# Layer 1 of a two-layer decoder: self rows a step earlier, context rows a step later, weight splits and biases moved

## What was changed

In layer 1, a double of self rows is normed and transposed in the CROSS half of odd steps (after the first three doubles, in steps -1, 0 and 1), a step ahead of before; its low part is made by VectorE in the next SELF half. Context rows are transposed in even steps. All weight pieces but the first two are split behind step -1; the first two low parts are made behind the statistics of the first pair. GpSimd's constants and TensorE's bias products move into the end of layer 0, and the folding of the biases to VectorE's start.

```diff
@@ layer 0, GpSimd and TensorE
+        w_att.set_constants(nc, pool)
         sum_heads(Pair(NP - 1, (NP - 1) % 2, (NP - 1) // 2), 1)
...
         weigh(Pair(NP - 1, (NP - 1) % 2, (NP - 1) // 2), 7)
+        w_att.multiply_biases(nc, pe, T[:, 0])
@@ AttentionWeights (set_constants: the seven GpSimd operations moved here as they were)
+    def multiply_biases(self, nc, pe, out):
+        pe.wait_ge(self.loaded, 16 * len(self.loads))
+        for at_col, raw, n, blocks in ((0, self.qkv, 0, 3 * G), (16, self.cq, 1, G)):
+            for m in range(blocks):
+                for kt in range(G):
+                    last = nc.tensor.matmul(out[:, at_col + m:at_col + m + 1], raw[:, kt, m * P:(m + 1) * P],
+                                            self.lnb[:, n, kt:kt + 1], start=(kt == 0), stop=(kt == G - 1))
+        last.then_inc(self.multiplied, 1)
@@ layer 1, the order of steps
-        yield CROSS, SELF, i - 2, i - 3, i + 3, i, i - 1
+        yield CROSS, SELF, i - 2, i - 3, None, i, i - 1
...
-        return [0, 1, 2] if i == FIRST else [i + 3] if pair(i + 3) is not None else []
+        if i < 2:
+            return [2 * i + 2, 2 * i + 3]
+        return [i + 4] if pair(i + 4) is not None else []
     def self_double(i):
-        d = 0 if i == FIRST else (i + 2) // 2 if i % 2 == 0 else None
+        d = i + 1 if i < 2 else (i + 3) // 2 if i % 2 == 1 else None
...
     def ctx_double(i):
-        return (i + 1) // 2 if i % 2 == 1 and (i + 1) // 2 < ND else None
+        return i // 2 if i % 2 == 0 and 0 <= i // 2 < ND else None
@@ ScalarE, behind the steps
             if i == -1:
-                split(2, 3)
+                split(2, 7)
...
-            if i == 0:
-                split(3, 7)
@@ VectorE
-        split(0, 2)
+        dve.wait_ge(w.multiplied, 1)
+        (folding of the biases, moved here from behind step -1)
...
             if i == -1:
-                split(2, 3)
+                split(2, 7)
             if i == 0:
-                split(3, 7)
...
+            if p == 0 and not o.cross:
+                split(0, 2)
...
+            if not a.cross and i > 1 and self_double(i - 1) is not None:
+                self_low(self_double(i - 1))
...
+            if a.cross and i < 1 and self_double(i) is not None:
+                self_low(self_double(i))
@@ TensorE
             if i == -1:
-                pe.wait_ge(s_lo, 3)
+                pe.wait_ge(s_lo, 2)
...
-                pe.wait_ge(s_lo, 7)
-                pe.wait_ge(s_bof, 2)
...
+                if i == 1:
+                    pe.wait_ge(s_bof, 2)
...
-                if i == FIRST:
-                    pe.wait_ge(o.done["hl"], 1)
             if a.cross and ctx_double(i) is not None:
                 d = ctx_double(i)
+                if self_double(i) is not None:
+                    pe.wait_ge(o.done["hl"], self_double(i) + 1)
```

More of the change, by code:

```diff
@@ L747, in __init__ @@
         self.m_self = sb("m_self", [P, S], F32)
+        self.ident = sb("ident1", [P, P], F32)
+        self.mask8 = sb("mask8", [P, 8], F32)
+        self.ma_self = sb("ma_self", [P, S], F32)
+        self.neghalf = sb("neghalf1", [P, 1], F32)
+        self.const, self.multiplied = sem("const1_set"), sem("bias_product")
         self.loaded = sem("w1_loaded")
@@ L760, in load, with set_constants @@
             sp.dma_start(dst, src, allow_slow_non_contiguous=True).then_inc(self.loaded, 16)
+    def set_constants(self, nc, pool):
+        ident, mask8, s_const = self.ident, self.mask8, self.const
+        nc.gpsimd.memset(ident[:], 0.0).then_inc(s_const, 1)
+        nc.gpsimd.memset(mask8[:], 1.0).then_inc(s_const, 1)
+        nc.gpsimd.memset(self.neghalf[:], -0.5).then_inc(s_const, 1)
+        pool.wait_ge(s_const, 3)
+        nc.gpsimd.affine_select(out=ident[:], in_=ident[:], compare_op=ALU.not_equal, fill=1.0, base=0,
+                                pattern=[[-1, P]], channel_multiplier=1).then_inc(s_const, 1)
+        nc.gpsimd.affine_select(out=mask8[:], in_=mask8[:], compare_op=ALU.is_ge, fill=0.0, base=0,
+                                pattern=[[-HD, 8]], channel_multiplier=1).then_inc(s_const, 1)
+        pool.wait_ge(s_const, 5)
+        nc.gpsimd.affine_select(out=mask8[:], in_=mask8[:], compare_op=ALU.is_ge, fill=0.0, base=HD - 1,
+                                pattern=[[HD, 8]], channel_multiplier=-1).then_inc(s_const, 1)
+        pool.wait_ge(self.loaded, 16 * len(self.loads))
+        nc.gpsimd.tensor_scalar(self.ma_self[:], self.m_self[:], 1e4, -1e4, ALU.mult, ALU.add).then_inc(s_const, 1)
+    def multiply_biases(self, nc, pe, out):
[6 more added lines that the diff above has]
+        last.then_inc(self.multiplied, 1)
 class MlpWeights:
@@ L829, in layer1_attentions @@
     pieces += [(w.kv[:], wkv_hi[:], wkv_lo[:], None), (w.co[:], wco_hi[:], wco_lo[:], None)]
-    ident = sb("ident1", [P, P], F32)
-    mask8 = sb("mask8", [P, 8], F32)
+    ident, mask8, ma_self, neghalf, s_const = w.ident, w.mask8, w.ma_self, w.neghalf, w.const
     mask2 = sb("mask2", [P, 2], F32)
-    ma_self = sb("ma_self", [P, S], F32)
     m_cross = sb("m_cross", [P, S], F32)
@@ L838, in layer1_attentions @@
     ctxl = sb("ctx_low", [P, 2, G, 2 * TOK], F32R)
-    neghalf = sb("neghalf1", [P, 1], F32)
     SP = psum[:, 0:4]
@@ L844, in layer1_attentions @@
     YV = Y[:, 0:NH * (HD + 1)].rearrange("p (h c) -> p h c", c=HD + 1)
-    s_const, s_hi, s_lo = sem("const1_set"), sem("w1_high"), sem("w1_low")
-    s_b, s_bf, s_vz0 = sem("bias_product"), sem("bias_folded"), sem("vz_zeroed")
+    s_hi, s_lo = sem("w1_high"), sem("w1_low")
+    s_bf, s_vz0 = sem("bias_folded"), sem("vz_zeroed")
     s_bo, s_bof = sem("value_bias_product"), sem("value_bias_folded")
@@ L873, in norm_pairs, with self_doubles @@
             return [i - 2] if pair(i - 2) is not None else []
-        return [0, 1, 2] if i == FIRST else [i + 3] if pair(i + 3) is not None else []
+        if i < 2:
+            return [2 * i + 2, 2 * i + 3]
+        return [i + 4] if pair(i + 4) is not None else []
     def self_double(i):
-        d = 0 if i == FIRST else (i + 2) // 2 if i % 2 == 0 else None
-        return d if d is not None and 0 <= d < ND else None
+        d = i + 1 if i < 2 else (i + 3) // 2 if i % 2 == 1 else None
+        return d if d is not None and d < ND else None
+    def self_doubles(i):
+        return count(i + 2 if i < 2 else (i + 5) // 2, ND)
     def ctx_double(i):
-        return (i + 1) // 2 if i % 2 == 1 and (i + 1) // 2 < ND else None
+        return i // 2 if i % 2 == 0 and 0 <= i // 2 < ND else None
     def qk_parts(i):
@@ L921, in _ @@
     def _(pool):
[L922 to L935, removed]
         def after(i):
@@ L1110, in split @@
                 split_low(nc, raw, hi, lo, scale).then_inc(s_lo, 1)
-        dve.wait_ge(w.loaded, 16 * len(w.loads))
-        split(0, 2)
+        dve.wait_ge(w.multiplied, 1)
+        nc.vector.tensor_tensor(bias1[:], SP[:, 0, 0:3 * G], bias1[:], ALU.add).then_inc(s_bf, 1)
+        nc.vector.tensor_tensor(bias2[:, 0:G], SP[:, 0, 16:16 + G], bias2[:, 0:G], ALU.add).then_inc(s_bf, 1)
+        dve.wait_ge(s_bf, 2)
+        nc.vector.tensor_scalar(bias1[:, 0:G], bias1[:, 0:G], SCALE1, None, ALU.mult).then_inc(s_bf, 1)
+        nc.vector.tensor_scalar(bias2[:, 0:G], bias2[:, 0:G], SCALE1, None, ALU.mult).then_inc(s_bf, 1)
+        dve.wait_ge(s_bf, 4)
         dve.wait_ge(s_const, 7)
@@ L1154, in norm, with self_low @@
             nc.vector.tensor_scalar(o.veps[:], o.mv[:, 1:2], EPS, None, ALU.add).then_inc(odone["veps"], 1)
+            if p == 0 and not o.cross:
+                split(0, 2)
+        def self_low(d):
+            dve.wait_ge(SELF.done["hh"], d + 1)
+            nc.vector.tensor_tensor(SELF.hl[:, d % 2].rearrange("p k t -> p (k t)"), T,
+                                    SELF.hh[:, d % 2].rearrange("p k t -> p (k t)").bitcast(F32), ALU.subtract
+                                    ).then_inc(SELF.done["hl"], 1)
         def kz_part(a, slot, g, base):
@@ L1246, in _ @@
         mm = nc.tensor.matmul
[L1247 to L1255, removed]
         pe.wait_ge(s_const, 7)
@@ L1366, in transpose_bank_free @@
             wait(pe, CROSS.done["hl"], count(i - 1 if a.cross else i - 2))
-            wait(pe, SELF.done["hl"], count((i - 1) // 2 + 2, ND) if i > FIRST else 0)
-            wait(pe, s_ctl, count(i // 2 + 1, ND) if i > FIRST else 0)
+            wait(pe, SELF.done["hl"], self_doubles(i - 1))
+            wait(pe, s_ctl, count((i - 1) // 2 + 1, ND))
         def half(i, a, o, f2, b1, f1, sm, b2):
```

## The computation

```python
ln_out = layernorm(hidden_states, ln1_s, ln1_b)
qkv = ln_out @ w_qkv + b_qkv
q, k, v = jnp.split(qkv, 3, axis=-1)
ctx = merge_heads(attention(split_heads(q), split_heads(k), split_heads(v), ltor_mask))
x = hidden_states + ctx @ w_ao + b_ao
ln_out = layernorm(x, ln2_s, ln2_b)
q = ln_out @ w_q + b_q
kv = encoder_states @ w_kv + b_kv
k, v = jnp.split(kv, 2, axis=-1)
ctx = merge_heads(attention(split_heads(q), split_heads(k), split_heads(v), cross_mask))
x = x + ctx @ w_co + b_co
ln_out = layernorm(x, ln3_s, ln3_b)
return x + gelu(ln_out @ w1 + b1) @ w2 + b2
```

## Where the time went without the edit

| what | measured |
|---|---|
| median of three runs | 863.38 us |
| the profiled execution: its own time, its span | 869.21 us, 867.3 us |
| TensorE busy over the span | 786.9 us, 91% |
| VectorE, ScalarE, GpSimd busy | 554.1, 480.5, 369.5 us |
| 440 to 460 us: TensorE busy, granted clock | 13.19 of 20 us, 0.74 |
| 460 to 480 us | 9.70 of 20 us, 0.59 |
| 480 to 500 us | 15.24 of 20 us, 0.82 |
| 540 to 560, 580 to 600, 620 to 640 us | 18.58, 19.30, 18.12 of 20 us, clock 1.00 |
| bias products at the start of layer 1 | 5.25 us (24 matmuls) and 1.84 us (8) |
| VectorE's low split of the first two weight pieces | 1.95 us, from 450.63 us |
| GpSimd's idle time ahead of its last head sum of layer 0 | 5.83 us |

### Profiler output for the unedited kernel

How to read it: one execution, slowest core, us unless ns; L and a number is a source line. 1 busy time by engine, 2 the same in 40 slices (tenths; PEclk the granted TensorE clock), 3 DMA queues, 4 the chain that set the end, 5 groups by cost and what they waited for, 6 DMA issues and landing times. The chain is left out here.

```text
span 867.3 us, 28556 instructions
## 1 busy us (share of the span) xinstructions
PE 786.9 (91%) x11300; PEld 681.8 (79%) x11300; DVE 554.1 (64%) x1173; ACT 480.5 (55%) x955; POOL 369.5 (43%) x506
## 2 busy tenths in 40 slices
PE   4899999999999999999975789999999987579997
PEld 3588888888888888888874678888888776479997
DVE  2677777777777777776533566777777755345552
ACT  2355555555565555556422467777777764254452
POOL 3223334433334424334232466777777763211011
PEclk9999999999999999999985799999999987579999
DMA  7111110011110011100012000000000000000001
GB/s 188 39 34 34 34 33 9 27 33 33 33 33 22 13 33 33 33 9 9 10 60 70 13 4 15 17 5 17 16 17 5 5 3 3 1 1 25 17 20 37
DMA packets 31745, 22.69 MB, mean 26 GB/s; under 512 B 13776, under 2 KB 30800, under 8 KB 31632
## 3 DMA queue, kind: packets, MB, share of 16 engines
q1 hardware_dynamic: 28992, 20.51, 8.3%
q10 hardware_dynamic: 2640, 0.53, 0.3%
HBM read 18.67 MB, written 2.10 MB: 24 GB/s over the span
## 5 line engine op out<-in xcount | busy, mean ns | idle before, releaser
L414 DVE TENSOR_REDUCE nmax<-banks 128x4 f32<-128x1024 f32 x128 | 156.5, 1222 | 64.2 <-PE banks L532 64.1
L329 ACT ACTIVATE pt<-banks 128x1024 f32<-128x1024 f32 x128 | 131.1, 1025 | 114.6 <-PE banks L573 114.6
L589 PE MATMUL banks<-vw,pt 128*64 128x65 f32 x4096 | 147.6, 225 | 0.0
L589 PEld LDWEIGHTS banks<-vw,pt 128*64 128x64 f32 x4096 | 129.8, 138 | 17.1 <-ACT pt L329 0.2
L567 PE MATMUL banks<-qh,ch 64*128 64x256 f32 x512 | 91.8, 330 | 0.5 <-ACT pt L329 0.2
L567 PEld LDWEIGHTS banks<-qh,ch 64*128 64x128 f32 x512 | 54.0, 185 | 34.0 <-issue 30.8
L573 PE MATMUL banks<-nm,first_row 64*128 64x256 f32 x512 | 78.8, 279 | 0.0
L571 PE MATMUL banks<-ql,ch 64*128 64x256 f32 x512 | 78.7, 279 | 0.0
L569 PE MATMUL banks<-qh,cl 64*128 64x256 f32 x512 | 78.5, 279 | 0.0
L315 ACT ACTIVATE qh<-banks,qbias 128x512 fp32r<-128x512 f32 x64 | 44.1, 690 | 58.6 <-PE banks L520 58.6
L230 POOL TENSOR_TENSOR rstd<-veps,neghalf 128x2 f32<-128x2 f32 x16 | 11.3, 704 | 151.2 <-DVE veps L398 151.2
(11 more groups left out here) (250 smaller groups left out, 2194.5 us busy)
## 6 DMA issues: line engine op xcount, KB each, us to landing
xd<-in_x SPq DMA_DIRECT2D x32, 128.0 KB, 2.7
cd<-in_ctx SPq DMA_DIRECT2D x32, 128.0 KB, 2.7
xp<-in_x SPq DMA_DIRECT2D x16, 128.0 KB, 2.1
ctx_tokens<-in_ctx SPq DMA_DIRECT2D x16, 128.0 KB, 2.2
w_raw<-in_L_xattn_w SPq DMA_DIRECT2D x2, 1024.0 KB, 6.5
out<-mlp_result SPq DMA_DIRECT2D x8, 256.0 KB, 2.1
nm<-nmaxt SPq DMA_DIRECT2D x64, 4.0 KB
w_qkv_raw<-in_L_xattn_w_qkv SPq DMA_DIRECT2D x1, 768.0 KB, 4.7
```

What stands on the lines that cost most here:

```text
L329: nc.scalar.activation(pt[:, slot:slot + 2].rearrange("p e t q -> p e (t q)"), T, ACT.Exp).then_inc(s_exp, 1)
L414: nc.vector.tensor_reduce(out=nmax[:, n, :, j], in_=M.rearrange("p e (t k) -> p e t k", t=QT), op=ALU.max, axis=AX.X, negate=True).then_in ...
L589: last = mm(Y[d % 2][half * 64:half * 64 + 64, at:at + C0 + 1], pt[:, d % 2 * 2 + e, kt, queries:queries + 64], vw[:, p.par, n, kt, 2 * j ...
```

## Expected

The prediction took TensorE to bound layer 1, except its first two steps, bound by a chain over all engines at half clock. Head 0.3 plus steady steps 4.5 gave 4.8 us gained: 858.5 us, range 852 to 864.5.

## On the chip

New time over old: 0.9954, so close to no change.

The changed kernel takes 861.06 us (median of 20 runs, 854.16 to 863.29) against 864.30 us before (20 runs beside them); the ratio is 0.9954, with a 95% interval of 0.9939 to 0.9968. It is faster by about 0.5%.

What follows compares the result with a forecast made beforehand.

Steps and rivals of the forecast that it cites:

- the head: Start of layer 1: 5.7 us gained before the first product, 2.9 lost in step 0, 2.5 in step 1; net gain 0.3.
- the removed wait: Steady steps of layer 1: 4.5 of 5.6 us credited as gain, as other waits take some.
- the first product: Start of layer 1 on TensorE: begins near 459 us instead of 464.65, 5.7 us gained.
- the bias products in the gap: End of layer 0: bias products, 7.1 us at half clock, take 3.6 at full clock and fill a 3.56 us gap.
- the give-back in steps 0 and 1: Steps 0 and 1 of layer 1: serial normings ahead of a transpose lose 2.9 us and 2.5 us.
- the slower ending: Steps 0 and 1: serial normings keep TensorE at half clock some 10 us longer, ending at 866 us; chance of slower 0.12.
- why the order costs: Steps 0 and 1: two pairs normed in series ahead of a transpose TensorE waits for; a second pair adds 2.15 us.
- the wait in the steady steps: Steady steps: TensorE's wait for the low part of the self rows disappears, 4.3 us over five doubles, about 1.3 earlier.
- this gain reaches the total: Whole kernel: the 4.5 us credited in the steady steps adds in full to the head's 0.3, making 4.8 us.

## Afterwards

### Why the prediction was right in the time, and which of its terms missed

The main cause: the moves in the head of layer 1 (bias products and constants in the end of layer 0, folding first, the first splits behind the first pair's statistics, the other splits all ahead of step 0) carry the measured gain. Alone they take the kernel from 866.04 to 860.98 us (ratio 0.9943), as much as the whole change does (860.71 us, 0.9930, in the same group of runs). The new order of steps alone takes 866.15 us against 865.68, ratio 1.0012 (0.9997 to 1.0027): its gain in the steady steps is spent in steps 0 and 1. The moves were not taken apart further.

Below, a step's scores are its first score products on TensorE, the steady steps are those from step 4 to step 15, and the drain runs from there to the first transpose of the MLP. Stretches are read from one trace of each kernel, with the second trace of the kernel before (865.88 us) as the base.

- **The time.** 858.5 us was predicted from a base of 863.38, a gain of 4.9 us. Measured are 861.06 against 864.30 us, a ratio of 0.9954, so 3.2 us; when both were run again it was 5.3 (860.71 against 866.04). The two terms of the sum come out in the traces: for the head, to which 0.3 us was given, they show 0.63 up to the scores of step 2 (0.06 in a second trace of the changed kernel), and for the removed wait, to which 4.5 was given, 4.96 from there to step 15 (4.92). What the sum lacks lies behind step 15: the drain took 64.76 us (64.72) against 63.72 and 64.35 in the two traces of before.
- **Right: the first product.** It was put near 459 us of the span and came at 458.51 (464.64 and 464.65 in the two traces of before).
- **Right: the bias products in the gap.** 3.6 us were estimated at full clock for what took 7.1 at half; they took 3.60 us from their start at 444.37 to the next transpose at 447.97, which is not later than before (448.37).
- **Right in sum, not in its parts: the give-back in steps 0 and 1.** Two pairs are normed in series there ahead of a transpose that TensorE waits for. 5.4 us were counted, 2.9 in step 0 and 2.5 in step 1, with the 2.09 us wait for the last weight split, which goes, already taken off. The costs named are 2.15 us for a second pair, in each step, and 2.6 for the context transpose; they add up to 6.9 us, not to the 7.5 that 5.4 and 2.09 make, and the other 0.6 us has no source. From the scores of step 0 to those of step 2 the changed kernel is 5.12 us longer (34.83 against 29.71; 5.69 in its second trace). But step 0 lost 1.24 us and step 1 lost 3.88: in step 0 the context transpose waited 1.40 us and not 2.6, and in step 1 half clock followed the wait, which was counted only in the slower ending. That the two misses cancel is luck.
- **What the order costs and the moves give there.** From the scores of step 0 to those of step 2 the order alone costs 7.67 us (37.38), and the moves alone gain 4.38 (25.33): nearly all of that before the scores of step 1 (13.84 us instead of 18.22), where the wait for the last split goes and most products run at full clock. With the order already in, the moves give 2.55 there; with the moves already in, the order costs 9.50.
- **Right in kind: why the order costs.** A second pair's statistics wait until the first pair is centred. With the statistics in two buffers the second centring followed 0.87 us behind the first instead of 2.39, TensorE's wait of 7.50 us fell to 5.99 and that of 4.40 to 3.17, and the kernel took 856.65 us, 4.06 less. From the end of layer 0 to the scores of step 4 it then takes 75.90 us, as with the moves alone (75.84), and the steady gain is kept.
- **Right: the wait in the steady steps.** TensorE's wait for the low part of the self rows (4.3 us over five doubles, that is row blocks of two pairs, and 1.3 for an earlier one) is gone from the trace. The stretch from step 4 to step 15 falls from 161.62 to 157.83 us, and the step with the earlier wait from 13.46 to 12.26, together 4.99 of the 5.6 us; another wait, for the low part of the cross rows, grew from 4.8 to 5.7 us, as was allowed for. The order alone gives the steady gain too (157.40), and with the wait put back the stretch is 161.21.
- **Not borne out: that this gain reaches the total.** The sum carries the steady gain to the end as it is. With the wait put back the kernel took 860.93 us, no more than the changed one. The drain of that kernel was traced at 59.41 us instead of 64.76, with the clock at 1.00 instead of 0.66 from 700 to 710 us. At the same mean clock of 0.950 the wait costs an estimated 4.3 us (864.89 and 865.01 against 860.06 to 860.77), but the kernel with the wait mostly ran at a higher one. Why the clock in the drain differs stays open.
- **The feared side.** Half clock did come in step 1: behind TensorE's wait of 4.40 us the clock is 0.51 from 495 to 500 us, and the products of step 2 start there at 0.21 us each instead of 0.12. It lasted about 5 us, not the 10 more that the slower ending of 866 us asked for. The Trainium skill (TensorE: Matmul & The Clock Gate, What's actually happening) tells of two levels, 1.2 GHz for an idle engine and 2.4 for a busy one; the trace agrees, with 0.50 or 0.51 after the wait and 1.00 later.

### What to carry to other kernels

A pipeline that starts a step earlier has to fetch the lead somewhere: look at which single buffers serialize the extra work in its first steps, here a few columns of statistics, before counting the steady gain. When a change has two parts, run each alone: the parts here are worth 5 us and nothing, though the trace of the part that nets nothing, the new order, shows 4.2 us gained in its steady steps. And a wait that is seen to go or come back in the trace is not yet time, as long as a later stretch at a varying clock can give or take more.

### What the runs showed of the hardware

GpSimd's small operations take far longer beside VectorE's low split. From the timeline of the changed kernel, VectorE's split and GpSimd's rstd and shift, beside it and after it:

```profile
450.94 1.94 DVE L840 SCALAR_TENSOR_TENSOR w_qkv_low<-w_qkv_raw,ln_scales,w_qkv_high 128x768 fp32r<-128x768 f32 x2
451.10 1.27 POOL L975 TENSOR_TENSOR self_rstd<-self_veps,neghalf 128x1 f32<-128x1 f32 x1 [3.29 <-DVE self_veps L1170]
...
452.47 0.53 POOL L977 TENSOR_SCALAR self_nmr<-self_mv,self_rstd 128x1 f32<-128x1 f32 x1
...
454.23 0.56 POOL L975 TENSOR_TENSOR self_rstd<-self_veps,neghalf 128x1 f32<-128x1 f32 x1 [1.22 <-DVE self_veps L1170]
454.89 0.26 POOL L977 TENSOR_SCALAR self_nmr<-self_mv,self_rstd 128x1 f32<-128x1 f32 x1
```

One column of rstd takes 1.27 us beside the split and 0.56 us without it, the shift 0.53 and 0.26, so the chosen place of the split costs the first pair an estimated 1 us. The same 1.27 us stand in all five traces with the split in this place. Beside a VectorE reduction of one input, in step 0, rstd took 0.55 us. The Trainium skill (SBUF — State Buffer, SBUF: two separate sides) says that a VectorE operation with two SBUF inputs and a GpSimd operation that reads SBUF exclude each other for the whole instruction; the trace agrees for GpSimd, with 0.71 us added to the first and 0.27 to the second. Whether VectorE's split is held up in turn no trace shows, since none has it without GpSimd operations beside it. In the kernel before it was two of the constants' operations that stood there: the last on the mask of heads and the term of the self mask took 1.01 and 1.00 us beside the split (from 450.70 and 451.69 us). Moved into the end of layer 0, where no split runs, they took 0.19 and 0.24 us (from 440.44 and 440.61).
